# Audio tower on one core: first batch's transfers reordered, unit 0 of the second block reordered

## What was changed

- SyncE writes the maxima rows of quarter 1 of batch 0 before it replicates q of batch 1.
- ScalarE's queue issues the three first replications of q (the high part) of batch 0; its work on the fourth piece comes after them.
- In the last steps of the first block, turning, the q/k projections and the splitting of unit 0 come two steps sooner. The last weighting of outputs by GpSimd and one set of scales move into the second block.
- In iteration 0 of the second block all scores and their row maxima come first, then the local products, the turning of the maxima, and the values; unit 1 is normalised by VectorE after the local products instead of at the start. The memory banks of TensorE's outputs are assigned in the new order.
- `weigh_outputs`, `out_r`, `inv_sum` and their semaphore are declared outside of both blocks, with the same contents.

```diff
--- before.py
+++ after.py
...
@@ -191,8 +188,9 @@
             replicate_k(sp, 0, 0, t)
         for t, j in sorted(enumerate(Q_PART), key=lambda tj: tj[1]):
-            sp.wait_ge((p_hi, p_mid, p_split)[j], 3)
-            replicate_q(sp, 0, 0, t)
+            if j > 0:
+                sp.wait_ge((p_hi, p_mid, p_split)[j], 3)
+                replicate_q(sp, 0, 0, t)
         sp.wait_ge(q_rep_done[0], REP)
@@ -228,9 +226,12 @@
                 spread(sp, it - 1, 0)
             maxima_rows(it, 0)
+            if it == 0:
+                maxima_rows(it, 1)
             if n < B:
                 replicate_all_q(n)
-            maxima_rows(it, 1)
+            if it > 0:
+                maxima_rows(it, 1)
             if n + 1 < B:
...
@@ -301,14 +293,14 @@
                 negative(n, "k")
             else:
-                weigh_outputs(it - 1, 2)
+                weigh_outputs(pool, it - 1, 2)
             if n < B:
                 residue(n, "q")
                 if it > 0:
                     negative(n, "k")
                 third_part(n, "q")
             if it > 0:
-                weigh_outputs(it - 1, 3)
+                weigh_outputs(pool, it - 1, 3)
             if n < B:
@@ -320,17 +312,15 @@
             if it == B - 1:
                 ahead["constants"](pool)
-            weigh_outputs(it, 0)
+            weigh_outputs(pool, it, 0)
             if it > 1:
                 ahead["scales"](pool, it - 2, plain_wait)
-            weigh_outputs(it, 1)
+            weigh_outputs(pool, it, 1)
         ahead["second_norm"](pool, 0, plain_wait)
         ahead["residual"](pool, 0)
-        ahead["scales"](pool, B - 2, plain_wait)
-        weigh_outputs(B - 1, 2)
         for i in range(4):
             ahead["middle_first"](pool, i)
-        weigh_outputs(B - 1, 3)
+        weigh_outputs(pool, B - 1, 2)
 
@@ -423,10 +413,18 @@
         first_exp(0)
         first_high(0)
-        for i in range(1, 4):
+        for i in range(1, 3):
             first_exp(i)
             first_middle(i - 1)
             first_high(i)
+        first_middle(2)
+        act.wait_ge(padded, PADDED)
+        act.wait_ge(p_hi, 3)
+        for t, j in enumerate(Q_PART):
+            if j == 0:
+                replicate_q(act, 0, 0, t)
+        first_exp(3)
+        first_high(3)
         first_middle(3)
...
@@ -589,12 +587,12 @@
             if s in (4, 10):
                 outputs(B - 1, 2 + (4, 10).index(s))
-            if s in (4, 5):
-                ahead["turned_first"](dve, ps_misc, s - 4)
-            if s in (6, 7, 8, 9):
-                ahead["split_first"](dve, ps_misc, s - 6)
-            if s in (8, 10):
-                ahead["rest_first"](dve, (s - 8) // 2)
+            if s in (2, 3):
+                ahead["turned_first"](dve, ps_misc, s - 2)
+            if s in (4, 5, 6, 7):
+                ahead["split_first"](dve, ps_misc, s - 4)
+            if s in (6, 8):
+                ahead["rest_first"](dve, (s - 6) // 2)
             if s in (1, 2, 3, 4):
@@ -732,10 +730,10 @@
             if n + 1 < B and s >= STEPS - AHEAD:
                 conv_tap(n + 1, (s - 18) // 3, s % 3)
-            if it == B and s in (3, 4):
-                ahead["turn_first"](pe, take, s - 3)
-            if it == B and s in (5, 6, 7, 8):
-                ahead["qk_first"](pe, take, s - 5)
+            if it == B and s in (1, 2):
+                ahead["turn_first"](pe, take, s - 1)
+            if it == B and s in (3, 4, 5, 6):
+                ahead["qk_first"](pe, take, s - 3)
 
@@ -1106,13 +1104,14 @@
     scores = [("scores", t, 1 if P * (t + 1) <= 512 else 2) for t in range(NT)]
     scores_T = [("scores_T", k, 1 if L - P * k <= 512 else 2) for k in range(NT)]
-    add(y, it, ("local", 0, 2), ("values", 0, 2), ("values", 1, 1), *scores[0:3], ("local", 1, 2))
+    add(it == 0, it, *scores, ("local", 0, 2), ("local", 1, 2), ("turn_max", 0, 1), ("values", 0, 2), ("values", 1, 1))
+    add(it > 0 and y, it, ("local", 0, 2), ("values", 0, 2), ("values", 1, 1), *scores[0:3], ("local", 1, 2))
     add(w, it - 2, ("ffn2", 2, 1))
     add(z, it - 1, ("turn3", 0, 2))
     add(x, it + 1, ("turn2", 0, 2))
-    add(y, it, *scores[3:NT])
+    add(it > 0 and y, it, *scores[3:NT])
     add(z, it - 1, ("logits", 0, 1), ("ffn1", 0, 2), ("ffn1", 1, 2))
-    add(y, it, ("turn_max", 0, 1))
+    add(it > 0 and y, it, ("turn_max", 0, 1))
     add(z, it - 1, ("ffn1", 2, 2), ("ffn1", 3, 2))
...
@@ -1301,6 +1300,7 @@
             pool.tensor_tensor(y_out[:, :, :], y_g[:, :, :], h2[:, n % 2, :, :], ALU.add).then_inc(S["z_out"], 1)
 
+        weigh_outputs(pool, B - 1, 3)
         for it in range(-1, B + 2):
@@ -1311,8 +1311,8 @@
             if z and it - 1 < B - 1:
                 weights(it - 1)
-            if it == 2:
-                G["scales"](pool, B - 1, plain_wait)
+            if it in (1, 2):
+                G["scales"](pool, B - 3 + it, plain_wait)
             if x:
@@ -1396,13 +1396,19 @@
         for it in range(-1, B + 1):
             x, y, z = 0 < it + 1 < B, 0 <= it < B, 0 <= it - 1 < B
-            if y:
+            if it == 0:
+                local(it, 0)
+                local(it, 1)
+                turned_max(it)
+                values(it, 0)
+                values(it, 1)
+            elif y:
                 local(it, 0)
                 values(it, 0)
                 values(it, 1)
             if z:
                 normalise_3(it - 1)
-            if y:
+            if y and it > 0:
                 local(it, 1)
@@ -1617,20 +1623,29 @@
                 dve.wait_ge(S["y_h2"], it)
                 statistics_3(it - 1)
-            if y:
+            if it == 0:
+                for t in range(NT):
+                    row_max(it, t)
+                maxima(it)
+                local(it, 0)
+                local(it, 1)
+                G["normalise"](dve, 1)
+                values(it, 0)
+                values(it, 1)
+            elif y:
                 local(it, 0)
                 values(it, 0)
             if z:
                 scale_3(it - 1)
                 normalise_3(it - 1)
-            if y:
+            if y and it > 0:
                 values(it, 1)
                 for t in range(3):
                     row_max(it, t)
                 local(it, 1)
             if w and it - 2 < B - 1:
                 transform(it - 2, 2)
-            if y:
+            if y and it > 0:
                 for t in range(3, NT):
@@ -1648,7 +1663,7 @@
                     dve.wait_ge(done, SPREAD * B)
                 G["statistics"](dve, B - 1, plain_wait)
-            if it + 2 < B:
+            if 0 <= it < B - 2:
                 G["normalise"](dve, it + 2)
@@ -1838,7 +1853,15 @@
         for it in range(-1, B + 2):
             x, y, z, w = 0 < it + 1 < B, 0 <= it < B, 0 <= it - 1 < B, 0 <= it - 2 < B
-            if y:
+            if it == 0:
+                for t in range(NT):
+                    scores(it, t)
+                local(it, 0)
+                local(it, 1)
+                turn_max(it)
+                values(it, 0)
+                values(it, 1)
+            elif y:
                 local(it, 0)
@@ -1895,6 +1918,9 @@
         hall = whole.enter_context(nc.sbuf_tensor("hall", [P, B * LP], F32))
         out_n = whole.enter_context(nc.sbuf_tensor("out_n", [P, NG, BLOCKS, DH], F32))
+        out_r = whole.enter_context(nc.sbuf_tensor("out_r", [P, 2, QL], F32))
+        inv_sum = whole.enter_context(nc.sbuf_tensor("inv_sum", [P, 2, QL // 32], F32))
+        o_inv = whole.enter_context(nc.semaphore("c_o_inv"))
         o_done = whole.enter_context(nc.semaphore("c_o_done"))
@@ -1906,7 +1932,16 @@
                                  out_n[32 * j:32 * j + 32, g, c:BLOCKS:P // 32, :]).then_inc(spread_done[g], 16)
 
-        outputs_of = (hall, out_n, o_done, spread_done, spread)
+        def weigh_outputs(pool, cb, i):
+            k, u = cb * 4 + i, i % 2
+            pool.wait_ge(o_inv, k + 1)
+            if u == 0 and cb > 0:
+                pool.wait_ge(spread_done[i // 2], SPREAD * cb)
+            nb = QL // 32
+            pool.tensor_tensor(out_n[:, i // 2, nb * u:nb * u + nb, :], out_r[:, k % 2, :].rearrange("p (b d) -> p b d", d=32)[:, :, 0:DH],
+                               inv_sum[:, k % 2, :].unsqueeze(2).broadcast_to([P, nb, DH]), ALU.mult).then_inc(o_done, 1)
+
+        outputs_of = (hall, out_r, inv_sum, o_inv, o_done, spread_done, weigh_outputs, spread)
         ahead = gated_ahead(nc, whole, hall, expand, project, pos_mult, router_T, w1_T, b1, w2_T, b2)
```

More of the change, by code:

```diff
@@ L55, in token_attention @@
 def token_attention(nc, ctx, outputs_of, ahead, x, wq, wk, wv, bq, bk, bv):
-    hall, out_n, o_done, spread_done, spread = outputs_of
+    hall, out_r, inv_sum, o_inv, o_done, spread_done, weigh_outputs, spread = outputs_of
     def sb(name, shape, dt):
@@ L84, in token_attention @@
     probs = sb("probs", [P, RING, QL], F32)
-    out_r = sb("out_r", [P, 2, QL], F32)
-    inv_sum = sb("inv_sum", [P, 2, QL // 32], F32)
```

(5 more changed lines are left out.)

## What the kernel has to compute

```python
# x: (8, 750, 128) fp32
def tok(x):                       # convolutional token attention, 8 heads of 16
    q, k, v = (elu(conv1d_valid(x, W, taps=3) + b) for W, b in ...)   # 748 positions
    return softmax(q @ k.T / 4) @ v                                   # per head

def attn(x):                      # gated unit with one causal head of width 16
    h = layer_norm(x) @ expand
    q, k, linear, pre = split(h, (16, 16, 256, 256))
    local, v = split(linear * gelu(pre), (128, 128))
    scores = softmax(q @ k.T / 4 + mask)        # mask: causal, sigmoid(rel + 4)
    return x + concat(local, scores @ v) @ project

def ffn(x):                       # router, 64 experts, 2 each, capacity 128
    p, e = top_k(softmax(x @ router_w.T), 2)
    y = gelu(x @ w1.T + b1) @ w2.T + b2
    return y * sum_of_kept(p)     # an assignment beyond the capacity is dropped

h = tok(x)
h = h + attn(layernorm(h))
h = h + ffn(layernorm(h))
```

## Baseline

| what | value |
|---|---|
| device time, median of 3 | 821.93 us (821.19 to 824.77) |
| profiled execution | 821.85 us |
| its span in the trace | 820.1 us |
| TensorE busy | 782.2 us (95%) |
| VectorE busy | 679.2 us (83%) |
| ScalarE busy | 504.4 us (62%) |
| GpSimd busy | 271.1 us (33%) |
| granted TensorE clock, 24 to 28 us, 28 to 32 us | 0.60, 0.55 |
| granted TensorE clock, 60 to 69 us | 0.50 |
| granted TensorE clock, 545 to 550 us, 550 to 555 us | 0.70, 0.61 |

### Profiler output for the unedited kernel

The page is one execution under the profiler, slowest core; times in us unless marked ns, Lnnn a source line. Parts: engine busy times, 40 slices in busy tenths (PEclk is TensorE's granted clock), DMA queues, the critical chain, the costliest instruction groups (busy, mean ns, idle before and its releaser), DMA issues. The chain is left out here.

```text
span 820.1 us, 15610 instructions
## 1 busy us (share of the span) xinstructions
PE 782.2 (95%) x5555; PEld 478.4 (58%) x5555; DVE 679.2 (83%) x1622; ACT 504.4 (62%) x1098; POOL 271.1 (33%) x281
## 2 busy tenths in 40 slices
PE   9779999999999999999999998869999999999997
PEld 5344564564564564564563343347778797787885
DVE  4786899899899899899889889457789787787856
ACT  4165677677677676776776676634645646556343
POOL 6254142142342342341342222522235252333312
PEclk9898999999999999999999999979999999999999
DMA  5224033133143144133133301100000000000001
GB/s 121 65 59 78 8 57 86 15 61 82 15 61 82 15 61 82 16 60 83 15 60 64 64 5 12 11 6 6 1 20 2 20 1 20 20 2 20 19 2 37
DMA packets 85676, 31.08 MB, mean 38 GB/s; under 512 B 58496, under 2 KB 84320, under 8 KB 85600
## 3 DMA queue, kind: packets, MB, share of 16 engines
q1 hardware_dynamic: 85456, 29.90, 19.5%
q10 hardware_dynamic: 144, 0.20, 0.1%
HBM read 4.76 MB, written 3.06 MB: 10 GB/s over the span
## 5 line engine op out<-in xcount | busy, mean ns | idle before, releaser
L450 ACT ACTIVATE probs<-ps_a 128x384 f32<-128x384 f32 (+1 forms) x732 | 299.9, 480 | 135.3 <-PE ps_a L650 133.0
L539 DVE TENSOR_REDUCE neg_max<-ps_a 128x1 f32<-128x512 f32 (+1 forms) x384 | 248.2, 679 | 45.3 <-PE ps_a L666 41.7
L650 PE MATMUL ps_a<-q_rep,k_rep 98*128 98x384 bf16 (+3 forms) x768 | 231.8, 325 | 8.8 <-DMA q_rep<-max_T 6.4
L666 PE MATMUL ps_a<-k_rep,q_rep 96*128 96x512 bf16 (+3 forms) x768 | 217.4, 326 | 10.3 <-DVE neg_max L539 5.4
L650 PEld LDWEIGHTS ps_a<-q_rep,k_rep 98*128 98x128 bf16 (+1 forms) x768 | 77.9, 102 | 102.2 <-issue 44.3
L681 PE MATMUL ps_pv<-probs,v_hat 128*32 128x364 f32 (+3 forms) x1536 | 135.9, 487 | 0.0
L666 PEld LDWEIGHTS ps_a<-k_rep,q_rep 96*128 96x128 bf16 (+1 forms) x768 | 75.1, 103 | 87.1 <-DVE neg_max L539 25.5
L541 DVE TENSOR_REDUCE neg_max<-ps_a 128x2 f32<-128x472 f32 x192 | 123.1, 641 | 0.0
L681 PEld LDWEIGHTS ps_pv<-probs,v_hat 128*32 128x32 f32 (+1 forms) x1536 | 43.7, 110 | 61.4 <-issue 42.1
L291 POOL TENSOR_TENSOR out_n<-out_r,inv_sum 128x192 f32<-128x192 f32 x32 | 17.0, 530 | 182.6 <-DVE inv_sum L520 178.0
L273 POOL TENSOR_SCALAR qk_e<-qk_e 128x748 f32<-128x748 f32 x14 | 38.0, 2713 | 28.9 <-ACT qk_e L370 28.9
(11 more groups left out here) (228 smaller groups left out, 1169.3 us busy)
## 6 DMA issues: line engine op xcount, KB each, us to landing
k_rep<-parts_k SPq DMA_DIRECT2D x96, 96.0 KB, 3.5
q_rep<-parts_q SPq DMA_DIRECT2D x96, 96.0 KB, 3.9
hall<-out_n SPq DMA_DIRECT2D x256, 12.0 KB, 1.8
xT<-in_x SPq DMA_DIRECT2D x8, 375.0 KB, 3.4
out_h<-y_out SPq DMA_DIRECT2D x7, 320.0 KB
q_rep<-max_T SPq DMA_DIRECT2D x32, 6.0 KB
w_sb<-in_w_T SPq DMA_DIRECT2D x2, 256.0 KB, 3.3
out_h<-y_out SPq DMA_DIRECT2D x8, 54.0 KB
```

The costliest lines, as they stand in the source:

```text
L450: act.activation(probs[0:rows(kt), n % RING, 0:w], ps_a[0:rows(kt), 3 + n % 3, 0:w], ACT.Exp, scale=DH ** -0.5).then_inc(p_ready, 1)
L539: dve.tensor_reduce(neg_max[0:rows(t), 0, col:col + 1], ps_a[0:rows(t), c, :], AX.X, ALU.max, negate=True).then_inc(sc_max, 1)
L650: pe.matmul(out[0:rows(kt), 0:QW[qh]], k_rep[0:KM, cb % 2, h, kt * P:kt * P + rows(kt)], q_rep[0:KM, cb % 2, qh, h, 0:QW[qh]], start=True, ...
L666: last = pe.matmul(out, q_rep[0:KS, it % 2, t // QT, h, t % QT * P:t % QT * P + rows(t)], k_rep[0:KS, it % 2, h, 512:L] if c == 2 else k_r ...
```

## Forecast, written ahead of the run

TensorE and waits ahead of it bound the first batch, a chain TensorE waits for the start of unit 0 in the second block. 7.0 + 0.5 + 1.1 + 4.0 - 0.6 = 12.0 us, 11.4 kept: 810.5 us, range 806.5 to 815.5.

## Timing with the edit

The edit saved 0.74% of the run time.

The changed kernel takes 817.63 us (median of 6, 814.65 to 817.78) against 822.75 us for the kernel before on the same chip (median of 6, 821.19 to 825.39). The ratio is 0.9926, with a 95% interval of 0.9906 to 0.9945: faster by 0.7%, or 4.5 to 7.7 us of 822.75; the two medians lie 5.1 us apart. The profiled execution took 817.78 us, its span is 816.0 us, 4.1 us less than before.

The account below looks back on a forecast made before the run.

Parts of the forecast that it names:

- 7.0 us: Batch 0, quarter 1: maxima rows issued first save 5.0 us of TensorE's wait and 2.0 us of low clock.
- up to 1 us: Batch 0, quarter 2: its maxima rows, issued behind the replications of batch 1, may cost this much; the sum subtracts 0.6.
- replications that start 4 us later: Batch 0: the replications of batch 1 start 4 us later, so the rows of quarter 2 behind them may cost time.
- The second queue: First replications: two issuing queues give 0.5 us, as the transfer engines are nearly full and the bytes stay.
- The end of the first block: Seam between the blocks: the last GpSimd weighting, 1.14 us, leaves the end of the first block, giving 1.1 us.
- Iteration 0 of the second block: Unit 0: values and local products fill the maxima waits; about 3.5 us plus about 0.5 us of low clock go.
- the later turning of unit 1: Second block, unit 0: of waits of 2.04 and 2.20 us only about 3.5 us go, as this turning also moves later.
- Absorption: Long stretches with TensorE over 90% busy: most of the saving reaches the end, some may be absorbed; 11.4 of 12.0 us kept.

## Looking back

### Why the direction was right and the size wrong

The prediction said 810.5 us, 806.5 to 815.5; measured were 817.63 us. It was faster, by 5.1 us between the medians where 11.4 us were forecast. Of the 4.1 us between the two traces, the first batch gave 1.05, the end of the first block 1.61 and unit 0 of the second block 2.55 us; unit 2 lost 0.94 us, and the rest is clock ahead of and behind the first block's long middle.

**Main cause: the wait for a transfer behind replications moved one quarter on.** In the kernel before, TensorE waited 5.43 us for the maxima rows of quarter 1 of the first batch, and ran at the low clock after it. The prediction took 7.0 us for moving those rows ahead of the 24 replications of the next batch, and allowed "up to 1 us" for the rows of quarter 2, which stay behind them (the sum takes off 0.6 us). This allowance is the step that failed. In the kernel before, the rows of quarter 2 became ready at 76.48 us, when the last replication had long been issued (68.98 us). In the changed kernel they lay ready at 67.70 us, in the middle of the replications of k, were issued at 70.64 us and had reached TensorE at 76.31 us; TensorE waited 4.63 us and then ran at a granted clock of 0.64 and 0.51. The first batch's stretch, from its first maxima rows to those of the next batch, shortened by 1.05 us instead of 6.4 us. With the rows of quarter 2 also issued ahead of the replications of k, and nothing else changed, the stretch was 7.45 us shorter than before (61.51 against 68.96 us) and the kernel took 812.81 us, which is 4.8 of the 7.1 us between forecast and measurement: the price of 7.0 us was about right for a wait removed, and wrong for one moved. With the rows of quarter 1 first as the only change to the kernel before, the wait at quarter 2 was 3.54 us and the kernel took 820.18 us, so it takes no other part of the change.

**What the allowance of 1 us left out.** The prediction reasoned from replications that start 4 us later. They started 2.9 us later for q (54.67 against 51.78 us) and 1.6 us later for k (63.00 against 61.39 us). What counted was TensorE: without its wait and its low clock in quarter 1 it had the rows of quarter 2 ready 8.8 us sooner, and asked for them at 71.7 us, where its last matmul ahead of the wait ended. The landing was also slow. From issue to TensorE the rows took 5.7 us (70.64 to 76.31 us) with the transfer engines' share at 1.13 in 68 to 72 us and 0.79 in 72 to 76 us, where the rows of quarter 1 in the kernel before had taken 2.6 us behind twelve replications (60.24 to 62.84 us). How much of the wait is the issue, 2.9 us late, and how much the landing, no run separates.

**The second queue (0.5 us expected): nothing.** TensorE waited 2.92 us for the first replications before and after. With one queue put back the kernel took 817.02 us against 817.63 us, and the wait was 2.8 us. The reason given for expecting little, nearly full transfer engines, fits; the half microsecond had no row behind it, and no run shows it. By the Trainium skill, page "DMA: Bandwidth & Descriptors", section "Issuing engines are not separate DMA queues", transfers started by different engines run on the same 16 transfer engines, and a second issuer only saves issue time; the trace of the changed kernel agrees, with a share of 1.18 in 16 to 20 us and the same 2.92 us.

**The end of the first block (1.1 us expected): 1.6 us.** From the last maxima rows to the start of the second block it took 20.18 us before and 18.57 us after; all five kernels with the shifted steps and the moved weighting showed 18.56 or 18.57 us. The mechanism was right: from VectorE's last reciprocal of the block to the start of the second it was 1.83 us before (533.43 to 535.26 us) and 0.59 us after (532.17 to 532.76 us), which is 1.24 us for the weighting. The other 0.37 us came ahead of it, perhaps from turning two steps sooner; no run shows that by itself.

**Iteration 0 of the second block (4.0 us expected): about 0.6 us for the order.** The prediction removed the two waits for the maxima, 2.04 and 2.20 us, and charged the later turning of unit 1 with about 0.7 us of them. This is the second step that failed. With iteration 0's old order put back, both waits returned and the kernel took 818.20 us, only 0.6 us more; the ratios of these two kernels to the one before (0.9945 and 0.9926) leave room for 1.6 us. In the new order TensorE starts 0.7 us later in the block, as its scores wait for buffers that VectorE clears, waits 1.6 us for unit 1, then ScalarE copies its turned rows and loads a table for 1.28 us before the first exponential, a load that used to lie under the wait for the rows. So the second chain, not the maxima, ended last: the first exponential came 14.09 us after the start of the block, and 13.26 us after it with the old order. With unit 1 normalised first, the product with the values came 1.06 us sooner after the start of the block and the kernel took 816.47 us. The whole stretch did shorten by 2.55 us; the 1.95 us beyond the order are also there with the old order in the changed kernel (18.27 against 20.22 us), with the clock at 1.00 in 536 to 540 us where the kernel before had 0.70 and 0.50. TensorE's wait at the start of the block was 1.39 us there and 2.64 us before; whether the shorter wait kept the clock up, or chance did, stays open. The changed kernel, with 2.06 us, had 0.50 and 0.66 in 534 to 538 us, and the kernel with one queue for the first replications, with 2.05 us, had 1.00 from 532 to 542 us.

**Not foreseen: 0.9 us lost in unit 2.** One set of scales moved from the first block into this unit's turn on GpSimd, so that GpSimd's residual addition of 1.81 us falls on a VectorE operation of 0.17 us, which then takes 1.71 us; TensorE waits 0.82 us. The two traces of kernels without the moved scales lack it, and take 56.04 us from the product with the values to the maxima rows of unit 2; all five with them show the operation at 1.71 or 1.72 us, and take 56.88 to 57.06 us. By the Trainium skill, page "SBUF — State Buffer", section "Who interferes with whom", VectorE and GpSimd share a port pair, which an operation of VectorE such as a tensor_scalar may take in its modes with two ports, and whoever issues first holds it for the whole instruction while the other is blocked. The trace agrees, as GpSimd's addition starts 0.13 us ahead of VectorE's operation and that ends 0.03 us after it. Moving the scales back alone wasn't tried, so the cause is read from the traces and not shown by an edit.

**The clock moved some of it by chance.** The changed kernel's trace is 1.32 us ahead at 38 us and loses 1.40 us in 498 to 514 us. Neither is an effect of the code: kernels with the same first instructions issued the first maxima rows at 37.81, 37.66, 39.61 and 39.24 us, with a granted clock of 0.90, 0.94, 0.62 and 0.68 in 28 to 32 us. The stretch that took 16.04 us, with the clock at 0.59 in 511 to 514 us, took 14.62 or 14.63 us in three kernels with the same code there, with the clock at 1.00 in 511 to 514 us in the one with one queue for the first replications, and 16.27 us in a fourth.

**Absorption was not the reason.** From batch 1 to the last batch the two traces differ by 0.08 us in 392 us; what was saved in batch 0 stayed saved.

### What to carry to other kernels

When a small urgent transfer is moved ahead of a block of large ones in a queue, list every later urgent transfer in the same queue and compute when it becomes ready, is issued and lands anew, with TensorE already ahead by what was saved: the wait may only move. A wait of the bottleneck engine has several chains ending close to each other; its removal is worth the distance to the next chain, so price the second chain (here a normalising, a copy and a table load) before booking the first one's wait. Look at moved filler work on GpSimd as well, for what VectorE does at its new place.

### What the runs showed of the hardware

- A transfer of 3 KB took 1.9 us from issue to its waiting reader with the transfer engines idle (547.33 to 549.22 us in the kernel before). One of 6 KB took 2.6 us behind twelve 96 KB replications in the kernel before, and 5.7 us behind twenty-four, issued almost without a pause, in the changed kernel (their share 1.13 in 68 to 72 us). Twelve such replications were issued in 7.6 us.
- The same wait of TensorE was followed by the low clock in one execution and not in another: after 2.06 us at the start of the second block the granted clock was 0.50 in 534 to 536 us, and after 2.05 us in another kernel 1.00 from 532 to 542 us. After the wait of 2.8 to 2.9 us ahead of the first scores, in 24 to 28 us, the granted clock was 0.50 to 0.71 in seven traces, and the first quarter then ended up to 1.95 us apart (37.66 to 39.61 us).
- A VectorE operation on 128x6 elements took 1.71 us instead of 0.17 us beside a GpSimd addition, which wasn't slowed (1.81 us in both).
